# A layer norm between two attention layers: two halves of row tiles, rows read from PSUM, and a transposed pair in another bank

## The edit

The work of the layer norm is ordered by halves. VectorE takes statistics and moments of tiles 0 and 1 and signals, then of tiles 2 and 3 and signals again; ScalarE computes `rstd2` in two halves, and `rstd` only for the core's own tiles. VectorE normalises straight from PSUM. ScalarE copies only tiles 0 and 1 to SBUF, which the residual still reads. The second transposed pair goes to bank 7, where it went to bank 3, which holds the rows of tile 3.

```diff
--- before.py
+++ after.py
@@ -299,7 +299,7 @@
 
         ROWS_AFTER = (2, 1)
 
-        OUT_BANKS, COLUMN_BANKS = (0, 1, 2, 3), (5, 3)
+        OUT_BANKS, COLUMN_BANKS = (0, 1, 2, 3), (5, 7)
         QUERY_BANKS = (2, 6)
 
         def av_bank(h, tile):
@@ -1151,12 +1151,20 @@
                 nc.scalar.activation(to, to, ACT.Exp, scale=-0.5).then_inc(done, 1)
 
 
-            for q in range(NT):
+            def own_rows(q):
                 act.wait_ge(s_stats, q + 1)
                 nc.scalar.activation(y0[:, q, :], ps[:, OUT_BANKS[q], 0:E], ACT.Copy).then_inc(s_y0, 1)
-            act.wait_ge(s_var1, 1)
-            inverse_root(rstd2[:], moments[:, :, 1], 1, eps_sq[:], 1 + LN_EPS, s_rstd2)
-            inverse_root(rstd[:], moments[:, :, 1], 2, eps[:], 1.0, s_rstd1)
+
+            def rows_half(half):
+                i = slice(NQ * half, NQ * (half + 1))
+                act.wait_ge(s_var1, half + 1)
+                inverse_root(rstd2[:, i], moments[:, i, 1], half + 1, eps_sq[:], 1 + LN_EPS, s_rstd2)
+
+            own_rows(0)
+            own_rows(1)
+            rows_half(0)
+            rows_half(1)
+            inverse_root(rstd[:, 0:NQ], moments[:, 0:NQ, 1], 3, eps[:], 1.0, s_rstd1)
 
             for half, bank in enumerate(COLUMN_BANKS):
                 act.wait_ge(s_xnT_ps, half + 1)
@@ -1227,7 +1235,7 @@
 
             for q in range(NQ):
                 act.wait_ge(s_var3, q + 1)
-                inverse_root(rstd3[:, q:q + 1], moments3[:, q, 1:2], 3 + q, eps[:], 1.0, s_std3)
+                inverse_root(rstd3[:, q:q + 1], moments3[:, q, 1:2], 4 + q, eps[:], 1.0, s_std3)
             for q in range(NQ):
                 act.wait_ge(s_hT_ps, q + 1)
                 nc.scalar.activation(hT[:, q * P:(q + 1) * P], ps[:, HT_BANKS[q], 0:P], ACT.Identity, scale=l("ln2_w"),
@@ -1474,16 +1482,18 @@
                 dve.wait_ge(s_stats, q + 1)
                 return nc.vector.bn_aggr(moments[:, q, :], stats[:, q, :])
 
-            for q in range(NT):
-                statistics(q)
-                if q:
-                    moments_of(q - 1)
-            moments_of(NT - 1).then_inc(s_var1, 1)
-            dve.wait_ge(s_y0, NT)
-            dve.wait_ge(s_rstd2, 1)
-            for q in range(NT):
-                nc.vector.tensor_scalar(xn[:, q, :], y0[:, q, :], moments[:, q, 0:1], rstd2[:, q:q + 1], ALU.subtract,
-                                        ALU.mult).then_inc(s_xn, 1)
+            for half in range(2):
+                for q in range(NQ * half, NQ * (half + 1)):
+                    statistics(q)
+                for q in range(NQ * half, NQ * (half + 1)):
+                    ins = moments_of(q)
+                ins.then_inc(s_var1, 1)
+            dve.wait_ge(s_y0, NQ)
+            for half in range(2):
+                dve.wait_ge(s_rstd2, half + 1)
+                for q in range(NQ * half, NQ * (half + 1)):
+                    nc.vector.tensor_scalar(xn[:, q, :], ps[:, OUT_BANKS[q], 0:E], moments[:, q, 0:1], rstd2[:, q:q + 1],
+                                            ALU.subtract, ALU.mult).then_inc(s_xn, 1)
```

## The computation

```python
def _layernorm(x, axis=-1, eps=1e-05):
    m = jnp.mean(x, axis=axis, keepdims=True)
    v = jnp.var(x, axis=axis, keepdims=True)
    return (x - m) / jnp.sqrt(v + eps)

def _L0_ffn_ref(x, ln1_w, ln1_b, ln2_w, ln2_b, w_qkv, b_qkv, w_o, b_o, w_gate, w1, b1, w2, b2):
    ...
    h = x + attention(layer_norm(x, ln1_w, ln1_b), w_qkv, b_qkv, w_o, b_o)
    return h + moe_ff(layer_norm(h, ln2_w, ln2_b), w_gate, w1, b1, w2, b2)

x = L0_attn_query
x = _layernorm(x + _L0_attn_ref(x, ...), axis=-1)
x = _layernorm(x + _L0_ffn_ref(x, ...), axis=-1)
return x
```

## The kernel as it stood

| what | value |
|---|---|
| median of 3 runs | 148.44 us (148.38 to 149.15) |
| profiled execution, its own time | 148.52 us |
| its span, slowest core | 147.0 us (cores 145.8 to 147.0) |
| PE busy | 123.5 us, 84% |
| DVE busy | 82.3 us, 56% |
| ACT busy | 85.5 us, 58% |
| POOL busy | 47.1 us, 32% |
| share of the chain that ended last | PE 54%, ACT 16%, DVE 14%, issue 10% |
| granted TensorE clock, mean of each core | 0.934 to 0.965 |

### One profiled run, no edit

The page is one execution under the profiler, slowest core; times in us unless marked ns, Lnnn a source line. Parts: engine busy times, 40 slices in busy tenths (PEclk is TensorE's granted clock), DMA queues, the critical chain, the costliest instruction groups (busy, mean ns, idle before and its releaser), DMA issues.

```text
span 147.0 us, 4593 instructions; the slowest of 8 cores (145.8 to 147.0 us)
## 1 busy us (share of the span) xinstructions
PE 123.5 (84%) x1623; PEld 82.5 (56%) x1623; DVE 82.3 (56%) x214; ACT 85.5 (58%) x180; POOL 47.1 (32%) x79
## 2 busy tenths in 40 slices
PE   5986688979756599799998999998977799999970
PEld 5563554639514567365553343433436599999960
DVE  1568878791477853457674668672154643333363
ACT  4066699791453652743688787889327815555440
POOL 7251767577991037395222211210001000000000
PEclk9999999998567558999999999999999999999997
DMA  2770998141000001004159810000000000000001
GB/s 78 162 236 14 222 280 234 20 69 45 4 0 4 7 20 45 0 10 124 49 164 298 290 49 0 4 0 0 4 2 0 0 0 7 0 0 0 0 4 38
DMA packets 8848, 9.13 MB, mean 62 GB/s; under 512 B 4762, under 2 KB 7450, under 8 KB 8314
## 3 DMA queue, kind: packets, MB, share of 16 engines
q1 hardware_dynamic: 8682, 8.77, 21.9%
q10 hardware_dynamic: 144, 0.06, 0.2%
HBM read 7.85 MB, written 0.98 MB: 60 GB/s over the span
## 4 chain that ended last, share of the span: by engine, by line
PE 54%; ACT 16%; DVE 14%; issue 10%; DMA 2%; DVEq 1%; ACTq 0%
PE ps L998 9%; PE ps L981 7%; PE ps L827 6%; PE ps L812 5%; PE ps L785 5%; PE ps L587 3%; DMA early_sb<-early 2%; PE ps L550 2%; PE ps L871 2%; ACT probs L1215 2%; PE ps L733 2%; PE ps L849 2%; PE ps L685 2%; ACT ex L1114 2%; PE ps L700 1%
## 5 line engine op out<-in xcount | busy, mean ns | idle before, releaser
L1520 DVE TENSOR_REDUCE neg_max<-ps 128x2 f32<-128x1024 f32 x16 | 19.2, 1222 | 7.1 <-PE ps L785 7.1
L1215 ACT ACTIVATE probs<-ps 128x512 f32<-128x512 f32 x32 | 18.4, 596 | 3.8 <-PE ps L812 3.0
L1243 ACT ACTIVATE Z<-ps,late_sb 128x256 f32<-128x256 f32 x32 | 13.3, 472 | 12.5 <-PE ps L981 12.3
L998 PE MATMUL ps<-w_sb,Z 128*128 128x128 f32 x128 | 15.5, 275 | 1.1 <-ACT Z L1243 1.1
L998 PEld LDWEIGHTS ps<-w_sb,Z 128*128 128x128 f32 x128 | 15.3, 192 | 1.7 <-issue 1.4
L981 PE MATMUL ps<-M,w_sb 128*128 128x256 f32 x64 | 15.0, 380 | 0.0
L1609 DVE SCALAR_TENSOR_TENSOR sq<-ps,weight,sq 128x128 f32<-128x128 f32 x16 | 5.6, 351 | 15.1 <-PE ps L998 15.1
L550 PE MATMUL ps<-idle 128*128 128x512 bf16 x41 | 13.8, 472 | 0.0
L812 PE MATMUL ps<-Qs,states 128*128 128x256 bf16 x64 | 11.8, 274 | 0.9 <-ACT probs L1215 0.3
L981 PEld LDWEIGHTS ps<-M,w_sb 128*128 128x128 f32 x64 | 11.6, 190 | 1.3
L827 PE MATMUL ps<-probs,Qblk 128*32 128x256 f32 x128 | 10.0, 389 | 0.0
(11 more groups left out here) (222 smaller groups left out, 244.0 us busy)
## 6 DMA issues: line engine op xcount, KB each, us to landing
w_sb<-w SPq DMA_DIRECT2D x4, 1024.0 KB, 11.1
states<-k_scratch SPq DMA_DIRECT2D x2, 288.0 KB
b_sb<-b SPq DMA_DIRECT2D x1, 512.0 KB, 6.0
k_scratch<-U SPq DMA_DIRECT2D x3, 128.0 KB
late_sb<-late SPq DMA_DIRECT2D x1, 347.0 KB, 6.6
Qs<-q_scratch SPq DMA_DIRECT2D x2, 144.0 KB
xT_sb<-xT SPq DMA_DIRECT2D x1, 256.0 KB, 3.3
x<-x_rows SPq DMA_DIRECT2D x1, 256.0 KB, 4.7
```

Of the source, the lines that this page charges most:

```text
L998: mm = nc.tensor.matmul(ps[:, down_banks(x)[q], 0:P], hidden[:, x % 2, f, q * P:(q + 1) * P], w2[:, x, f, :], start=f == 0, stop=f == FF_B ...
L1215: nc.scalar.activation(probs[:, g % 2, k, j:j + 2, :].rearrange("p j t -> p (j t)"), ps[:, TILE_BANKS[k % 2], :], ACT.Exp).then_inc(s_prob ...
L1243: nc.scalar.activation(hidden[:, x % 2, f, :], ps[:, bank, c:c + OWN], ACT.Gelu_apprx_tanh, bias=late[:, n:n + 1]).then_inc(s_gelu, 1)
L1520: nc.vector.tensor_reduce(neg_max[:, p % 2, j * NQ:(j + 1) * NQ], ps[:, 2 * (u % 2):2 * (u % 2) + 2, :], AX, ALU.max, negate=True).then_in ...
```

## Forecast, written ahead of the run

The prediction took the chain of waits through the layer norm to K as the bound: minus 0.3 us of 148.44, mostly kept, gives 148.15 us, range 147.4 to 148.8; faster 0.18, same 0.74, slower 0.08.

## Timing with the edit

The edit hardly moved the run time (-0.43%).

The changed kernel takes 147.98 us (median of 9 runs), the kernel before beside it 148.59 us (9 runs). The ratio is 0.9957, 95% interval 0.9943 to 0.9970: 0.43% faster, about 0.64 us of 148.6. Ratios and mean spans in this document leave out slow executions, those in which the cores of one die took over 1% longer at a lower clock, or which lie over 1.5% above the fastest of their kernel, as one of these nine does (150.08 us). The profiled execution took 148.17 us, with a span of 146.6 us on the slowest core (145.4 to 146.6).

What follows compares the result with a forecast made beforehand.

Steps and rivals of the forecast that it cites:

- Copies and statistics end together: Layer norm before K: ScalarE's copies end at 59.36 us, statistics at 59.27, so removing copies alone gives under 0.1 us.
- The first half can be normalised as soon as the second half's statistics are through: Layer norm on VectorE: scale ready at 59.5 us, normalisation starts at about 59.6 to 59.65, 0.4 us earlier.
- A read from PSUM takes 410 ns where one from SBUF takes 342: VectorE's normalising subtraction and multiplication: slower from PSUM, leaving the first tile 0.35 us earlier, the second about 0.3.
- The last tile ends 0.08 us earlier, K's first product starts 0.3 us earlier and its second follows closely: End of layer norm into K: last tile near 61.1 us instead of 61.18, first K product about 0.3 us earlier.
- The reason given for the second: K's second product: it follows closely because the transposed second half no longer waits behind the first on ScalarE.
- The local gain is kept: After K: GpSimd's clearing ends at 65.37 us, moving only 0.1, but TensorE's filler ends later, at 65.90; most gain kept.
- All later stages follow in the same order and only shift: Everything after that gate: same order, moved by the gain, with no further change claimed.
- The strongest case for slower: Second half ends the chain, its logarithm, exponential and slower reads unhidden, costing 0.70 us again: 149.3 us; slower 0.08.

## Afterwards

### Why the forecast of a small gain held, and why the gain was twice its size

The forecast was 148.15 us within 147.4 to 148.8, most likely no difference beyond 0.5%, by a sum of minus 0.3 us. Measured were 147.98 us and 0.9957 (0.9943 to 0.9970), about minus 0.64 us. The range holds it with room, but more than half of the gain came from a place that the forecast did not look at, so the number is in part luck. The main cause has two parts. The halves shorten the layer norm's stretch, from the output projection to the first spread of the queries, by 0.24 us (8.48 to 8.24, on seven of eight cores in each profiled execution). And one more instruction on VectorE moves a pause of about 0.36 us off the critical path in the last layer norm, 80 us later: from the last expert product to the last statistics it was 1.13 us and is 0.78, on all eight cores. Together 0.59 us.

- **Copies and statistics end together, so removing copies alone gives nothing.** Right. With PSUM reads and two copies but no halves, normalisation began 2.71 us after the first output projection product, exactly as before.
- **The first half can be normalised as soon as the second half's statistics are through, 0.4 us earlier.** Right in kind: 0.54 us earlier (2.17 us after the output projection's first product, where it was 2.71). The order by halves put off the end of the moments by 0.17 us and not by the 0.33 to 0.38 that the sum allowed (2.08 us after that product, where it was 1.91), and the first scale came at 2.06. The second half's logarithm and exponential run under the first half's normalisation.
- **A read from PSUM takes 410 ns where one from SBUF takes 342.** Right: the changed instruction takes 406 ns at the median. Without halves the four tiles took 1.36 us where they took 1.11, and the stretch grew to 8.73 us. The Trainium skill, page "Perfetto Trace Analysis", section "Optimizing Scalar/DVE Operations", gives VectorE about 60 ns of access overhead on SBUF and about 125 ns on PSUM for each instruction, as engine-busy time. From start to start the tiles follow each other by 0.26 us from SBUF and by 0.32 us from PSUM, and the 0.06 us between them agree with it. The section puts the latency in a profile at about twice the overhead; here the durations differ by the same 64 ns (406 less 342), not by twice that.
- **The last tile ends 0.08 us earlier, K's first product starts 0.3 us earlier and its second follows closely: minus 0.3 us.** Nearly right. The last tile ended 0.22 us earlier and the first product started 0.34 us earlier; the second waited 0.12 us for its half, which left 0.24 us. The reason given for the second, that its half would no longer wait behind the first on ScalarE, was a misreading: in the kernel before, ScalarE already stood idle for 0.12 us between the two copies of the transposed pairs and waited for the transposes, and with the change it stands idle for 0.30 us there.
- **The local gain is kept, since the filler after V and not GpSimd's clearing ends last.** Right: 8.24 us from the output projection to the first spread of the queries, and 76.37 us from there to the last product, where it was 76.38. The clearing's last piece ended 0.23 us earlier and not 0.1, still ahead of the filler.
- **All later stages follow in the same order and only shift.** This is the step that failed, and with it the size of the sum. The last layer norm became 0.35 us shorter without a changed line. The kernel before with one redundant VectorE wait added lost the same pause (0.76 us instead of 1.13 from the last expert product to the last statistics), and the changed kernel with one wait less got it back (1.11 us). The trace of the kernel before shows it: 0.41 us of issue between the last sum and the last statistics, where the same step in the changed kernel has 0.04.
- **The strongest case for slower was an unhidden second logarithm, 149.3 us.** It did not come, since the second half's scale was ready 2.76 us after the output projection's first product, before VectorE had finished the first half's tiles (2.89). The danger was elsewhere. With the PSUM reads but without the halves TensorE sat idle 0.62 us before the first transpose (0.56 us before the change, 0.08 us with it) and again for parts of the next 2 us, and on three of eight cores the granted clock then fell to 0.50 for some 3 us: 1.55 us on each such core, 150.18 us for the median run. The idle time before the transposes is not the whole reason: the five other cores had 0.62 to 0.63 us as well and kept the clock, and so did all eight cores of the kernel before with one redundant wait.

The halves alone carry the gain of this stage. With all four copies kept and the tiles read from SBUF the stretch was 8.23 us, so reading from PSUM and dropping two copies are together worth nothing to it here, and the other bank is only what the PSUM reads need.

The pause stands at a fixed place in VectorE's instruction stream. Counted in the traces with its waits, it is ahead of the 444th recorded VectorE instruction in every profiled kernel that shows it at the end, and in all eight a like one is ahead of the 316th, 128 earlier. With no instruction added the 444th is the last statistics. With two added it is the last sum. With one added it is the wait between them, and the pause is not to be seen, because it runs under the sum's own 0.36 us. The place near 109 us shows such hiding: from the start of the instruction before the 316th to the 316th it is 0.42 us behind a wait, and 0.39 us both behind moments that take 0.18 us and behind statistics that take 0.30 us, so the longer the instruction before it, the less idle time is left (0.40, 0.21 and 0.09 us).

The traces also point to what it is. The page of the kernel before lists few transfers on the instruction queues, eight of them inside the span on this one:

```profile
q14 instruction: 8, 0.07, 0.1%
```

On every core of every profiled kernel such a transfer, of 8192 bytes, starts 0.62 to 0.96 us after the 444th VectorE instruction, and another 0.63 to 0.93 us after the 316th. The Trainium skill, page "Runtime: NRT & Kernel Launch", section "Instruction fetch mechanics", says that an engine's instructions are streamed in blocks, of 256 instructions, and that the cost of crossing a block boundary is "mostly hidden". The trace agrees that the place is fixed by instruction count and goes with an instruction transfer. But the two places are 128 instructions apart, and about 0.36 us was not hidden. That the pause is such a crossing fits all of this and was not tested by itself.

Open too: in the runs with one wait more or less the whole times, at 1.0005 (0.9978 to 1.0032) and 1.0001 (0.9955 to 1.0048), are too scattered to confirm the pause's worth by themselves. It rests on the traces, and on the changed kernel's cores: 0.55 us less of mean span, where stretch and tail give 0.59.

### What to carry to other kernels

Split a reduce, scale and apply sequence in halves when two engines hand it back and forth: the second half's hand-over hides behind the first half's work, and here it was this order, not the saved copies or the read's source, that gave the 0.24 us. Before crediting a small gain to a change, measure the changed stage and every later stage from one fixed event to the next in both traces; a difference in a stage with no changed line can be a pause that follows the number of instructions. A wait that is met at once can be added or removed to test that, and a variant that lengthens TensorE's idle time should be looked at on all cores for a fallen clock.

### What was not expected of the hardware

- VectorE has a pause of about 0.36 us at fixed places in its instruction stream, ahead of its 316th and its 444th recorded instruction, and an instruction transfer of 8192 bytes starts 0.6 to 1.0 us after each. One redundant wait moves the pause on or off the critical path: 1.11 to 1.13 us from the last product to the last statistics, or 0.76 to 0.78 us, the same on all eight cores.
- With two VectorE instructions more than the kernel before, and two copies more on ScalarE than the changed kernel, the time of a run exceeded the slowest core's span by 2.21 us at the median, where it is 1.53 to 1.57 us in the other kernels. A stage can gain 0.25 us and the kernel nothing.
- With the layer norm slower by 0.25 us through its reads from PSUM, TensorE's idle time before the transposes was 0.62 to 0.63 us instead of 0.56, and the granted clock fell from 1.00 to 0.50 on three of eight cores. The other five kept it, and so did all eight cores of the kernel with one redundant wait, which were idle for 0.62 to 0.63 us too. This one gap alone does not decide; what else does was not tested.
